# State-space stage of a network of eight layers: input as TensorE weights in four column positions, Toeplitz blocks as the moving operand

**Trace summary.** The page is one execution under the profiler, slowest core; times in us unless marked ns, Lnnn a source line. Parts: engine busy times, 40 slices in busy tenths (PEclk is TensorE's granted clock), DMA queues, the critical chain, the costliest instruction groups (busy, mean ns, idle before and its releaser), DMA issues. The chain is left out here.

```text
span 6249.7 us, 158738 instructions
## 1 busy us (share of the span) xinstructions
PE 5029.6 (80%) x66752; PEld 3081.7 (49%) x66752; DVE 4284.4 (69%) x6410; ACT 2321.7 (37%) x3185; POOL 3091.4 (49%) x1867
## 2 busy tenths in 40 slices
PE   4899699979997999799889988998496766852567
PEld 2556345545454545455445544554395554631345
DVE  4455299959994999599869976997401564524995
ACT  1444255525552544355435543554100332210232
POOL 4730077727772777277637754775130224764111
PEclk9999899989998999899999999999655786765665
DMA  3000000000000000000000000000140221233000
GB/s 109 1 4 2 27 9 12 7 26 10 10 7 25 11 9 7 26 10 11 8 24 9 11 21 12 10 10 22 68 173 27 64 58 42 66 93 66 1 1 14
DMA packets 224949, 175.51 MB, mean 28 GB/s; under 512 B 127625, under 2 KB 196248, under 8 KB 222616
## 3 DMA queue, kind: packets, MB, share of 16 engines
q1 hardware_dynamic: 198136, 127.81, 7.1%
q0 software_dynamic: 25856, 34.30, 2.2%
q10 hardware_dynamic: 288, 3.34, 0.1%
HBM read 103.01 MB, written 50.96 MB: 25 GB/s over the span
## 5 line engine op out<-in xcount | busy, mean ns | idle before, releaser
L1180 POOL TENSOR_TENSOR Lrn<-Lss,Lmhalf 128x16 f32<-128x16 f32 x384 | 1119.6, 2916 | 534.1 <-DVE Lss L1096 534.1
L936 PE MATMUL LpsT<-Luw,LxsT 128*32 128x512 f32 x6144 | 822.4, 606 | 59.6 <-issue 35.8
L1186 POOL TENSOR_TENSOR Lra<-Lra,Lrn 128x1024 f32<-128x1024 f32 x384 | 730.9, 1903 | 45.4 <-POOL Lrn L1180 30.4
L1027 ACT ACTIVATE LU<-LpsT 128x512 f32<-128x512 f32 x768 | 456.8, 595 | 541.2 <-PE LpsT L936 541.1
L1092 DVE TENSOR_REDUCE Lss<-Lsq 128x16 f32<-128x1024 f32 x384 | 466.4, 1215 | 153.5 <-ACT Lsq L1023 151.0
L1198 POOL TENSOR_TENSOR Lpr<-Lpr,Lrden 128x1024 f32<-128x1024 f32 x192 | 365.2, 1902 | 284.5 <-DVE Lrden L1158 284.5
L1114 DVE TENSOR_TENSOR Lra<-Lra,Lrb 128x1024 f32<-128x1024 f32 x384 | 468.7, 1220 | 6.5
L924 PE MATMUL LpsK<-Lwqk,LxsT 128*128 128x512 f32 x768 | 400.0, 645 | 46.2 <-ACT LkT L1044 32.9
L957 PE MATMUL LpsU<-LkT,LqT 64*32 64x64 f32 x24576 | 425.1, 219 | 0.0
L924 PE MATMUL LpsQ<-Lwqk,LxsT 128*128 128x512 f32 x768 | 390.4, 632 | 36.8 <-ACT LqT L1032 15.6
L969 PEld LDWEIGHTS LpsO<-LU,LPT 128*32 128x32 f32 x12288 | 346.9, 111 | 141.2 <-issue 109.0
(11 more groups left out here) (584 smaller groups left out, 10430.8 us busy)
## 6 DMA issues: line engine op xcount, KB each, us to landing
Rtoep<-Kernels SPq DMA_DIRECT2D x8, 4096.0 KB, 14.0
Lwqk<-L_ffn_Wqkv SPq DMA_DIRECT2D x7, 1024.0 KB, 5.1
Lxs<-XF SPq DMA_DIRECT2D x50, 128.0 KB
Lxs<-XF SPq DMA_DIRECT2D x50, 127.0 KB
LxsA<-LXA SPq DMA_DIRECT2D x48, 128.0 KB
LxsA<-LXA SPq DMA_DIRECT2D x48, 127.0 KB
BySlot<-L_ffn_c_empty SPq DMA_DIRECT2D x1, 5152.0 KB, 32.9
Cxb<-BySlot SPq DMA_DIRECT2D x16, 322.0 KB, 3.2
```

Of the source, the lines that this page charges most:

```text
L936: m = nc.tensor.matmul(psT[32 * q:32 * q + 32, :], xsT[:, par, j, 32 * n:32 * n + 32], uw[:, q, :, :], start=True, stop=True, tile_positio ...
L1027: nc.scalar.activation(U[:, j, n, :], psT[:], ACT.Copy).then_inc(S["u_copied"], 1)
L1180: nc.gpsimd.tensor_tensor(rn[:, 16 * s:16 * s + 16], ss[:, 16 * s:16 * s + 16], mhalf[:, 16 * s:16 * s + 16], ALU.pow).then_inc(S["rn_read ...
L1186: nc.gpsimd.tensor_tensor(A, A, bcast(rn[:, 16 * s:16 * s + 16], 2, LD), ALU.mult).then_inc(S[nrm], 1)
```

**Starting point.**

| what | value |
| --- | --- |
| time, median of 3 runs | 6240.76 us (6240.58 to 6257.54) |
| profiled execution: time / span | 6251.55 us / 6249.7 us |
| `state_space`: first small load issued, first Toeplitz load issued, first matmul | 4508.25, 4512.42, 4527.7 us |
| first part ends (last copy into `Y` begins) | 4746.4 us |
| second part, start of the moments of sequences 0 to 4 | 4747.25, 4763.18, 4779.03, 4794.90, 4810.76 us |
| one sequence on VectorE: moments 0.87, aggregation 0.38, epsilon 0.17, normalising 1.12, each addition 0.69 | us |
| one sequence on ScalarE: table load 1.28, gelu 0.78 | us |
| Toeplitz loads | 8 of 4096 KB, 14.0 us from issue to landing (median) |
| `send_tokens`: 64 indirect DMAs | 61.5 us busy, 23.7 us idle between |
| DMA in 4480:4530, 4530:4580, 4580:4630, 4630:4680, 4680:4730 | 127, 197, 184, 168, 84 GB/s |
| mean granted TensorE clock over the whole span | 0.868 |

**Computes.**

```python
def _L1_attn_ref(x, A, Bm, Cm, Dm, ln_w, ln_b, W_out, b_out):
    def step(h, x_t):
        h = jnp.einsum('dnm,bdm->bdn', A, h) + Bm[None] * x_t[..., None]
        y_t = jnp.einsum('dn,bdn->bd', Cm, h) + Dm * x_t
        return (h, y_t)
    _, y = jax.lax.scan(step, h0, jnp.swapaxes(x, 0, 1))
    y = jnp.swapaxes(y, 0, 1)
    y = _layernorm(y, ln_w, ln_b)
    y = jax.nn.gelu(y, approximate=False)
    y = y @ W_out.T + b_out
    return x + y
...
xn = _layernorm(x, axis=-1)
x = x + _L1_attn_ref(xn, ...) + _L1_ffn_ref(xn, ...)
```

**Patch.** In the first part the operands change places. VectorE first makes `xj`, a copy of the input with zeros ahead of each sequence, so that 32 columns (8 sequences x 4 blocks) for any lag lie together. These 32 columns are now the weights, in one of four column positions of TensorE (one for each of four channels), and the 128 x 128 Toeplitz block moves. All four lags take 32 columns. The result has (channel, block, sequence) on partitions and tokens along the free axis; ScalarE keeps it in `Z`, TensorE turns it back by four transposes for each 16 channels, and VectorE puts it into `Y`. The loads are now 32 of 1 MB in four slots, and the code is unrolled. In the second part most buffers exist twice, turning of a sequence is placed ahead of the projection of the one before, the bias is added by one matmul of 512 columns in place of four of 128, and the addition of the input to the residual is done once, at the start. Two blocks that raised semaphores and one that loaded constants are gone or merged.

```diff
--- before.py
+++ after.py
@@ -173,122 +173,176 @@
 
 def state_space(nc, X, XF, c, w, scratch, R):
 
-
     with ExitStack() as ctx:
         sb = lambda n, s, d=F32: ctx.enter_context(nc.sbuf_tensor("R" + n, s, d))
         ps = lambda n, s, d=F32: ctx.enter_context(nc.psum_tensor("R" + n, s, d))
         sem = lambda n: ctx.enter_context(nc.semaphore("R" + n))
-        GD = 16
-        toep = sb("toep", [P, 2, GD, SEQ])
+        GD, SLOT = 4, 4
+        NG = P // GD
+        toep = sb("toep", [P, SLOT, GD, SEQ])
+        xj = sb("xj", [P, D, 7 * B])
+        Z = sb("Z", [P, 2, 512])
         Y = sb("Y", [P, 32, D])
-        wo = sb("wo", [P, D]); bo = sb("bo", [1, D]); ones1 = sb("ones1", [1, P]); lnp = sb("lnp", [P, 2]); flip = sb("flip", [P, P])
-        st = sb("st", [P, 4, 6]); mv = sb("mv", [P, 4, 2]); ve = sb("ve", [P, 4]); rs = sb("rs", [P, 4]); mh = sb("mh", [P, 4])
-        xn4 = sb("xn4", [P, 4, D]); gT = sb("gT", [P, 512])
-        conv = ps("conv", [P, 2, 512]); psT = ps("psT", [P, 512]); psO = ps("psO", [P, 512])
+        wo = sb("wo", [P, D]); bo = sb("bo", [1, 4, D]); ones1 = sb("ones1", [1, P]); lnp = sb("lnp", [P, 2]); flip = sb("flip", [P, P])
+        st = sb("st", [P, 2, 4, 6]); mv = sb("mv", [P, 2, 4, 2]); ve = sb("ve", [P, 2, 4]); rs = sb("rs", [P, 2, 4]); mh = sb("mh", [P, 4])
+        xn4 = sb("xn4", [P, 2, 4, D]); gT = sb("gT", [P, 2, 512])
+        conv = ps("conv", [P, 2, 512]); psZ = ps("psZ", [P, 2, 512]); psT = ps("psT", [P, 2, 512]); psO = ps("psO", [P, 2, 512])
         ident = c["ident"]
-        S = {n: sem(n) for n in """loaded toep_loaded0 toep_loaded1 conv_done conv_copied
-          bn aggr eps rstd xhat turned gelu out added passed""".split()}
-        start_at_one(nc, S, "conv_done conv_copied")
-        start_at_one(nc, S, "conv_done conv_copied gelu added out rstd turned xhat")
+        S = {n: sem(n) for n in """loaded toep_loaded0 toep_loaded1 toep_loaded2 toep_loaded3 set xj_ready conv_done z_kept z_turned y_kept
+          bn aggr eps rstd xhat turned gelu out added""".split()}
         with nc.Block() as block:
             @block.sync
             def _(sp):
+                def load(i):
+                    if i >= SLOT:
+                        sp.wait_ge(S["conv_done"], i - SLOT + 1)
+                    src = bass.AP(scratch.tensor, i * (GD * 640), [[1, P], [640, GD], [1, SEQ]])
+                    sp.dma_start(toep[:, i % SLOT], src).then_inc(S["toep_loaded%d" % (i % SLOT)], 16)
+
+                for i in range(SLOT):
+                    load(i)
                 L = S["loaded"]
                 sp.dma_start(wo[:], w["W_outT"]).then_inc(L, 16)
-                sp.dma_start(bo[:], w["b_out"].unsqueeze(0)).then_inc(L, 16)
+                for j in range(4):
+                    sp.dma_start(bo[:, j, :], w["b_out"].unsqueeze(0)).then_inc(L, 16)
                 sp.dma_start(lnp[:, 0:1], w["ln_w"].unsqueeze(1)).then_inc(L, 16)
                 sp.dma_start(lnp[:, 1:2], w["ln_b"].unsqueeze(1)).then_inc(L, 16)
                 sp.dma_start(flip[:], w["c_flip"]).then_inc(L, 16)
-                sp.wait_ge(L, 80)
-            @block.gpsimd
...
-                        sp.dma_start(toep[:, slot], src).then_inc(S["toep_loaded%d" % slot], 16)
+                for i in range(SLOT, NG):
+                    load(i)
+                sp.wait_ge(L, 128)
+
             @block.tensor
             def _(pe):
-                with pe.Fori(0, P // GD // 2) as i:
-                    for slot in range(2):
...
-                    pe.wait_ge(S["xhat"], b + 2)
+                def taps(i, q, lag):
+                    return toep[:, i % SLOT, q, SEQ - P - lag * P:SEQ - lag * P]
+
+                def convolve(i):
+                    n = i // 4
+                    pe.wait_ge(S["toep_loaded%d" % (i % SLOT)], 16 * (i // SLOT) + 16)
+                    if i % 4 == 0 and n >= 2:
+                        pe.wait_ge(S["z_kept"], n - 1)
+                    for lag in range(4):
+                        for q in range(GD):
+                            m = nc.tensor.matmul(conv[32 * q:32 * q + 32, n % 2, (i % 4) * P:(i % 4 + 1) * P], xj[:, GD * i + q, B * (3 - lag):B * (7 - lag)], taps(i, q, lag),
+                                                 start=(lag == 0), stop=(lag == 3), skip_group_check=True, tile_position=(0, 32 * q))
+                    m.then_inc(S["conv_done"], 1)
+
+                def turn_z(n):
+                    pe.wait_ge(S["z_kept"], n + 1)
+                    if n >= 2:
+                        pe.wait_ge(S["y_kept"], n - 1)
+                    for k in range(4):
+                        m = nc.tensor.transpose(psZ[:, n % 2, k * P:(k + 1) * P], Z[:, n % 2, k * P:(k + 1) * P], ident[:])
+                    m.then_inc(S["z_turned"], 1)
+
+                def turn_y(b):
+                    pe.wait_ge(S["xhat"], b + 1)
+                    if b >= 2:
+                        pe.wait_ge(S["gelu"], b - 1)
+                    for j in range(4):
+                        m = nc.tensor.matmul(psT[:, b % 2, j * P:(j + 1) * P], xn4[:, b % 2, j, :], flip[:], start=True, stop=True)
+                    m.then_inc(S["turned"], 1)
+
+                def project(b):
+                    if b >= 2:
+                        pe.wait_ge(S["added"], b)
+                    nc.tensor.matmul(psO[:, b % 2, :], ones1[:], bo[:].rearrange("p j c -> p (j c)"), start=True, stop=False, skip_group_check=True)
                     pe.wait_ge(S["gelu"], b + 1)
                     for j in range(4):
-                        m = nc.tensor.matmul(psT[:, j * P:(j + 1) * P], xn4[:, j, :], flip[:], start=True, stop=True)
-                    m.then_inc(S["turned"], 1)
...
-                        m = nc.tensor.matmul(o, gT[:, j * P:(j + 1) * P], wo[:], start=False, stop=True)
+                        m = nc.tensor.matmul(psO[:, b % 2, j * P:(j + 1) * P], gT[:, b % 2, j * P:(j + 1) * P], wo[:], start=False, stop=True, skip_group_check=True)
                     m.then_inc(S["out"], 1)
+
+                pe.wait_ge(S["xj_ready"], 1)
+                for i in range(NG):
+                    convolve(i)
+                    if i % 4 == 1 and i > 4:
+                        turn_z(i // 4 - 1)
+                turn_z(NG // 4 - 1)
+                pe.wait_ge(S["loaded"], 128)
+                pe.wait_ge(S["set"], 2)
+                turn_y(0)
+                for b in range(B):
+                    if b + 1 < B:
+                        turn_y(b + 1)
+                    project(b)
+
             @block.scalar
             def _(act):
-                with act.Fori(0, P // GD // 2) as i:
-                    for slot in range(2):
...
-                    nc.scalar.activation(gT[:], psT[:], ACT.Gelu, bias=lnp[:, 1:2], scale=lnp[:, 0:1]).then_inc(S["gelu"], 1)
+                for n in range(NG // 4):
+                    act.wait_ge(S["conv_done"], 4 * n + 4)
+                    if n >= 2:
+                        act.wait_ge(S["z_turned"], n - 1)
+                    nc.scalar.activation(Z[:, n % 2, :], conv[:, n % 2, :], ACT.Copy).then_inc(S["z_kept"], 1)
+                act.wait_ge(S["loaded"], 128)
+                for b in range(B):
+                    act.wait_ge(S["turned"], b + 1)
+                    if b >= 2:
+                        act.wait_ge(S["out"], b - 1)
+                    nc.scalar.activation(gT[:, b % 2, :], psT[:, b % 2, :], ACT.Gelu, bias=lnp[:, 1:2], scale=lnp[:, 0:1]).then_inc(S["gelu"], 1)
+
             @block.vector
             def _(v):
                 Yv = Y[:].rearrange("p (b j) c -> p b j c", b=B)
                 Xv = X[:].rearrange("p (b j) c -> p b j c", b=B)
-                v.wait_ge(S["conv_copied"], P // GD + 2)
-                with v.Fori(0, B) as b:
+                nc.vector.memset(xj[:, :, 0:3 * B], 0.0)
+                for j in range(4):
+                    m = nc.vector.tensor_copy(xj[:, :, B * (3 + j):B * (4 + j)], XF[:, :, 1 + j, :].rearrange("p b c -> p c b"))
+                m.then_inc(S["xj_ready"], 1)
+                nc.vector.memset(ones1[:], 1.0).then_inc(S["set"], 1)
+                nc.vector.tensor_tensor(Xv, XF[:, :, 1:5, :], Xv, ALU.add).then_inc(S["added"], 1)
+                v.wait_ge(S["added"], 1)
+
+                def keep_y(n):
+                    v.wait_ge(S["z_turned"], n + 1)
+                    src = psZ[:, n % 2, :].rearrange("p (c j b) -> p c j b", j=4, b=B)
+                    nc.vector.tensor_copy(Y[:].rearrange("p (b j) c -> p c j b", b=B)[:, 16 * n:16 * n + 16], src).then_inc(S["y_kept"], 1)
+
+                def moments(b):
                     for j in range(4):
-                        m = nc.vector.bn_stats(st[:, j, :], Yv[:, b, j, :])
+                        m = nc.vector.bn_stats(st[:, b % 2, j, :], Yv[:, b, j, :])
                     m.then_inc(S["bn"], 1)
                     v.wait_ge(S["bn"], b + 1)
-                    v.sem_inc(S["passed"], 1)
+                    if b >= 2:
```

(56 more changed lines are left out.)

**Outcome.** New time over old: 0.9702, so faster.

The changed kernel takes 6065.65 us (6058.17 to 6072.91, 4 runs) against 6248.29 us for the kernel before in the same comparison: a ratio of 0.9702, 95% interval 0.9683 to 0.9721. Its profiled execution took 6058.17 us with a span of 6056.3 us.

| | before | after | gain |
| --- | --- | --- | --- |
| first part, to the first moments | 239.0 us (4508.25 to 4747.25) | 106.0 us (4503.48 to 4609.5) | 133.0 |
| second part, to the next stage's first load | 127.9 us (to 4875.19) | 72.2 us (to 4681.66) | 55.7 |
| whole stage | 366.9 us | 178.2 us | 188.7 |

What follows compares the result with a forecast made beforehand. Loads were to bound the first part (125 us saved), a ring of VectorE and TensorE the second (53 us saved): 6240.8 - 125 - 53 = 6063 us; predicted 6064 us, range 6030 to 6115.

Steps and rivals of the forecast that it cites:

- DMA as the new limit: First part: TensorE's records need 64 us, below what the loads need; 38 MB at 365 GB/s take 104 us.
- The forecast for the first part: First part of the stage: ends near 4622 instead of 4747, 125 us saved.
- the last group with its copies and its turning: End of the first part: copy, turn and copy again of the last group take 7 us.
- 27.8 us of waiting for the first load: First part before the change: TensorE's 1024 records stand behind 27.8 us of waiting for the first load.
- The positions side by side: Convolution: four column positions overlap, 62 ns a record at clock 0.50, so 1024 records need 64 us.
- its danger: Convolution: positions do not overlap, records take 213 ns or more, first part 60 us longer, about 6250 us; slower 0.03.
- The turning back: First part on TensorE: turning the result back takes some 16 us more.
- the ring: Second part: projection, addition, moments, normalising, turning take about 9.5 us a sequence; eight take about 74 us instead of 127.
- TensorE's own work: Second part: TensorE's work per sequence falls from 2.1 + 5.9 us to about 5.7 us.
- Losses allowed for: Beside the sum: loads slowed by slot waits, sends and fetching unrolled code would cost 10 to 40 us.
- a clock that rises in the second part: Second part: a rising clock would take some 15 us more off, beside the sum.

**Why the prediction was right, and where a step of it was not needed.**

**The main cause.** The swap of the convolution's operands brought the larger part of the gain: the first part fell by 133.0 us of the stage's 188.7. Before, TensorE loaded a Toeplitz block of 128 columns of float32 as weights for at most 32 moving columns; its weight loads were busy for 218.5 us, the whole convolution, with a record every 213 ns at a granted clock of 0.50. The group in the kernel before:

```profile
L234 PEld LDWEIGHTS Rconv<-XF,Rtoep 128*128 128x128 f32 x1024 | 218.5, 333 | 27.8 <-issue 27.8
```

How many columns moved made no difference: with 8 to 32 of them, as in the kernel before, the matmuls were busy for 218.6 us, and with 32 in every one, as with the operands put back, for 218.7. With the input as 32-column weights and the block moving, the same 1024 records take 52.2 us, and the 106.0 us of the first part are set by the loads. With the operands alone put back into the changed kernel the first part took 227.9 us and the whole 6183.15 us (ratio to the kernel before 0.9879, against 0.9702 with the full change). That run kept the new loads of 1 MB in four slots and the new second part, so neither of these makes the first part short. The Trainium skill, page TensorEngine Tiling (Array Packing), section Performance Considerations, recommends just this for a moving operand of at most 32 columns: swap the stationary and the streaming operand and tile by columns. This case's runs agree as to the swap; what the tiling by columns added is told below, as far as a run shows it.

**DMA as the new limit: right, with the rate 7% too low.** The forecast was that TensorE falls below what the loads need, and that these run at 365 GB/s, worked out from half-used stretches of the kernel before, for 104 us. The changed kernel has the DMA engines full at 390 to 393 GB/s, and the last block is there 102.5 us after the first load's issue. With 1.5 MB in place of 1 MB a load, and the matmuls unchanged, the first part grew from 106.0 to 152.3 us, more than the 43 us that the added 16.8 MB take at 392 GB/s: no slack. The higher rate alone would have saved 7 us (38 MB at 392 GB/s are 97 us), but the engines were not full at either end: 154 GB/s in the first 3.5 us, 97 GB/s in the last 3 us. So the loads came out only 1.5 us shorter than forecast. The forecast for the first part, counted from the stage's start, was 114 us. Of the 8 us between that and 106.0, the loads make up 1.5, the last group with its copies and its turning 3.5 (3.5 us in place of 7), and the other 3 lie in the forecast's own sum: 104 and 7 us from 4508 end at 4619, not at the 4622 that it gave. Its 27.8 us of waiting for the first load were read from a group whose idle time begins before the stage does; from the stage's start to the first matmul it was 19.4 us. The sum did not use them.

The Trainium skill, page DMA: Bandwidth & Descriptors, section Measured (HBM→SBUF), gives each of two cores that stream from one HBM about 358 GB/s and measures more with one core alone. This kernel runs on one core, and its 387 GB/s in a stretch with GpSimd idle and the Toeplitz loads all but alone agree with the second case; these loads read the same 320 KB of DRAM over and over (33.5 MB in all), and no run shows what that does to the rate.

**The positions side by side: true, but not needed.** The prediction rested TensorE's relief on four column positions overlapping, 62 ns a record at the low clock, and named as its danger that without the overlap a record takes 213 ns. The overlap is there: 32 records took 1.94 us at a granted clock of 0.50 (61 ns each) and 1.08 us at 1.00 (34 ns). Two such bursts of the changed kernel, the first at 1.00, the second at 0.50:

```profile
4535.49 1.08 PE L227 MATMUL Rconv<-Rtoep,Rxj 128*32 128x128 f32 x32 [2.13 <-DMA Rtoep<-Kernels]
...
4539.31 1.94 PE L227 MATMUL Rconv<-Rtoep,Rxj 128*32 128x128 f32 x32 [2.74 <-DMA Rtoep<-Kernels]
```

But with the loops changed so that each position's matmuls come one behind the other, a record took 77 ns and the kernel 6070.93 us, a ratio of 0.9707 against 0.9702. The step that failed is the price put on that danger: 213 ns was the price of loading 128 columns of weights at the clock of 0.50, not of a lack of overlap. With 32-column weights and 128 moving columns the mean load record is 112 ns, and the granted clock in those stretches was 1.00, so TensorE needed 78.8 us, still less than the loads. What 32-column weights in a single column position would cost was not run. The turning back took 8.0 us of TensorE, half the 16 forecast.

**The second part: the ring was right, TensorE's own work put too low.** Double buffers were forecast to bring a sequence from 15.87 us to about 9.5, limited by a ring in which VectorE adds a sequence before it normalises the next but one; measured were 9.29 us, and 72.2 us for the part against a forecast of 74. TensorE's own work for a sequence was put at 5.7 us and took 6.2 (16.6 us each for turning, bias and projection of eight sequences). With the old second part behind the new first one the kernel took 6125.8 us, with a second part of 127.6 us, so this half of the change is worth 55 us. These 55 us are of the double buffers, the new order, the merged bias and the single addition together; no run takes them apart. One more thing went with them that the prediction did not name: before, ScalarE loaded its table again ahead of the gelu of each sequence, 1.28 us in the chain each time, 10.3 us in all; in the changed kernel it does so once. A line of the kernel before:

```profile
4769.39 1.28 ACT L258 ACT_TABLE_LOAD   x1 [13.79 <-PE RpsT L240]
```

With the addition moved behind the normalising, the ring opened and the part took 33.1 us. What had been mis-sized ahead of that run was what the ring cost: not 19 us but 39. With the ring the granted clock had stayed at 0.50, without it it was 0.98, and the same turning took 1.16 us in place of 2.08. A wait goes with the low clock in another run too: with the positions one after another, the second part's first bias matmul ran at the high clock (1.12 us), and the one behind the first wait of 3.21 us took 2.07 us.

**Losses allowed for that did not come.** Beside its sum the prediction allowed 10 to 40 us for slot waits, sends and the fetching of unrolled code, and some 15 us the other way for a clock that rises in the second part; in the changed kernel it stayed at 0.50 there. The DMA engines stayed full in spite of the slot waits; the sends did slow down, with the first two taking 7.2 and 4.8 us and their busy time rising from 61.5 to 71.3 us, but on GpSimd, where they were done some 15 us before the second part began. The instruction queue moved 565 packets in place of 559 over the whole kernel. That the total came within 2 us of the forecast is partly luck: the first part was forecast 8 us too long and the second 2 us, so that the stage gained 188.7 us in the profiled executions and not 178. By the medians the gain was 182.6 us, and the kernel before was 7.5 us slower in this comparison than the time that the forecast started from; the 4.6 us gained beyond the 178 make up for most of that.

**What to carry to other kernels.**

When the weight load row is busy as long as the matmuls and few columns move, swap the operands: a float32 block of 128 columns should move, and the narrow operand be the weights, even if the result then has to be turned back (8.0 us of TensorE here against 166 saved). Before crediting overlap of positions, ask what the next limit is; here DMA hid the difference. After double buffering, follow one period through the timeline: one addition placed ahead of a normalising held a ring of 9.29 us. Waits in a ring can cost twice: here opening it also brought TensorE from a granted clock of 0.50 to 0.98.

**What the runs showed of the hardware that was not expected.**

- A TensorE without a gap was not granted the higher clock. With 128-column weights and 32 moving columns it was busy for 50.00 of 50 us and granted 0.50 for the whole convolution; with 32-column weights and 128 moving columns, one position after another, it was granted 1.00 at 14.5 to 17.7 busy us of 20.
- The clock also differed between runs of the same work. In the second part's first 8.4 us TensorE had no gap above 0.28 us in the changed kernel and stayed at 0.50; with the addition moved, the same matmuls went to 1.00 after 4 us. What makes the difference no run shows.
- More overlap went with a lower clock: side by side the same matmuls ran at 0.59 to 0.67 and left TensorE idle for longer, one after another at 1.00. So undoing the overlap cost 26 ns a record (51 to 77 ns); against a side-by-side burst at the high clock (34 ns) it would have been 43 ns. Whether the overlap or the longer waits for DMA kept the clock low is not shown.
- The records of a weight load get shorter with fewer columns, but not in proportion: in float32 333 ns for 128 columns and 177 ns for 32 at a granted clock of 0.50, 110 ns for 32 at 1.00 (medians). Records overlap (those of 333 ns come 213 ns apart), so these are not the times that the loads keep TensorE busy. The Trainium skill, page TensorE: Matmul & The Clock Gate, section LDWEIGHTS (loading the stationary operand), has the time go with the number of columns; by these records it falls with them, but by less than in proportion.
